# Moving set-up work of a transformer block between GpSimd, ScalarE and VectorE, and its last expert sum but one to VectorE

## The chip, the cores and the metric

The kernel runs on the eight cores of one Trainium2 chip. Each core takes one sequence of 512 tokens with 128 features, and no core waits for another. The metric is the device time of the slowest core, in microseconds. A core has five engines that run side by side and meet only at semaphores: TensorE (PE, matrix products into PSUM), VectorE (DVE), ScalarE (ACT), GpSimd (POOL) and SyncE (SP), which issues the DMAs. SBUF is the working memory and PSUM holds the products.

## The reference

```python
mod = (_silu(L0_c) @ L0_wmod).reshape(L0_c.shape[0], 6, 1, -1)
sa, ca, ga, sb, cb, gb = (mod[:, 0], mod[:, 1], mod[:, 2], mod[:, 3], mod[:, 4], mod[:, 5])
ga = (2 * (ga >= 0) - 1) * jnp.maximum(jnp.abs(ga), 0.25)
gb = (2 * (gb >= 0) - 1) * jnp.maximum(jnp.abs(gb), 0.25)
h = _layernorm(x, axis=-1) * (1 + ca) + sa
x = x + ga * attention(h)
h = _layernorm(x, axis=-1) * (1 + cb) + sb
x = x + gb * experts(h)
```

Attention has 16 heads of 8 features with a causal mask. Queries and keys are a product with rotary angles and a gelu; values come from 32 latents (a product and a gelu). The experts are one shared and 16 routed ones, of which each token weighs 8: `down(silu(gate(h)) * up(h))`, summed with weights. `ga` and `gb` are the two signed gates: a vector of 128 each, kept away from zero by 0.25.

## The kernel before, in words

Everything stays on the core. Tokens are cut into two halves of 256 for attention and experts. The heads lie in four quads of four lanes. A kernel run has these stages.

**Set-up.** Two DMAs bring the tokens and the modulation. TensorE runs products of zeros meanwhile (`keep_warm`, L790). VectorE normalises the tokens: `norm_stats`, three Newton steps for the reciprocal root (L575 to L579), and four `xn` tiles (L584). TensorE transposes them (L803), VectorE applies the modulation to give `hT` (L598), and TensorE makes the query and key products (L808), the latents (L810) and the other modulation rows, the gates among them (L813, L815). Meanwhile GpSimd fills `sel` and a part of `k_stack`, waits for the projection weights, copies the identity into `sel` in six casts (L279) and fills `ckv` and `mcol` (L281, L282). `sel` holds the selector matrices that spread queries and keys over lanes, and its first reader is TensorE at L821.

**Gates.** ScalarE copies the gate rows out of PSUM (L403 to L406); VectorE makes the signed gates from them (`signed_gates`, L603 to L610); GpSimd folds them into the output weights and the residual (L296 to L300) and, piece by piece, into the down weights (`gated_weights`, L314). Between them, ScalarE makes two gelu copies of queries and of keys (L399, L400), and VectorE the low parts (`low_part`, L621).

**Queries, keys, values.** TensorE spreads queries and keys (L821, L822) into two PSUM banks in turn. ScalarE copies queries (L415) and latents (L411). ScalarE and VectorE share the keys (L426, L433, L641).

**Attention.** For each quad: rows of scores for the maxima (L881, L883), maxima on VectorE (L664), a split of them on GpSimd (`split_max`, L328, L330), a turn on TensorE (`maxima`, L892), columns of scores (L911), exponentials on ScalarE (L465), the mask on GpSimd (L337) and the product with values (L928). GpSimd fits in the low parts of the expert weights (`low_weights`, L308).

**Experts.** Each of 34 steps (17 experts, two halves) is six products for gate and up (L990 to L992), a tanh (L490), two VectorE operations (L732, L741), the down product (L1002), a weighing on ScalarE (L505) and a sum on GpSimd (`add_expert`, L350). The last step is added by VectorE straight from PSUM (L780) and stored.

The order of the steps from the first queries on is not written out: `work_orders` builds a graph of steps with planned durations and, per engine, picks the next one by its longest way to the end, corrected by the table `FAVOUR`. The resulting lists are what the engines run in program order. `("warm", n, ...)` steps are products of zeros that the planner puts into planned gaps of TensorE (L1028). What stands ahead of the lists, set-up and gates, is written by hand.

Of the kernel before, what the change touches and what calls it, by code (L numbers as in the profile page):

```python
# [20 lines left out]
NF = NE + 1  # L21
# [57 lines left out]
def adaln_block(nc, x, mod_in, proj_in, trig, wv, late_in, mask, wg, wu, wd, out):  # L79
    with ExitStack() as ctx:  # L80
# [3 lines left out]
        def sem(name):  # L84
            return ctx.enter_context(nc.semaphore(name))
# [106 lines left out]
        act_const, dve_keys, act_gates, dve_gates = sem("act_const"), sem("dve_keys"), sem("act_gates"), sem("dve_gates")  # L192
# [16 lines left out]
        act_th, dve_p, dve_hid, act_ye, pool_sum, dve_out = sem("act_th"), sem("dve_p"), sem("dve_hid"), sem("act_ye"), sem("pool_sum"), sem("dve_out")  # L209
# [59 lines left out]
        def _(pool):  # L269
            pool.memset(sel[:, :, :, :].bitcast(F32), 0.0).then_inc(pool_zero, 1)  # L270
            pool.memset(k_stack[:, 1, :, :].bitcast(F32), 0.0).then_inc(pool_keys, 1)

            pool.wait_ge(pool_zero, 1)
            pool.wait_ge(proj_loaded, 16)
            src = ident.rearrange("p (c g d) -> p g c d", c=LANES, g=QUADS)
# [14 lines left out]
            for r in range(2):  # L290
# [3 lines left out]
            pool.wait_ge(late_loaded, 16)  # L294
            pool.wait_ge(dve_gates, 4)
            pool.tensor_tensor(wo_ga[:, :], late_sb[:, LATE_WO:LATE_BO], gates[:, 0, :], ALU.mult).then_inc(pool_wo, 1)  # L296
            pool.tensor_tensor(bo_ga[:, :], late_sb[:, LATE_BO:LATE_GATE], gates[:, 0, :], ALU.mult).then_inc(pool_wo, 1)
            pool.wait_ge(pool_wo, 2)
            pool.wait_ge(pe_hT, 1)
            pool.tensor_tensor(xb[:, :, :], xt[:, :, :], bo_ga[:, :].rearrange("p (a e) -> p a e", a=1).broadcast_to([P, NT, E]),  # L300
                               ALU.add).then_inc(pool_xb, 1)

# [7 lines left out]
            def gated_weights(j):  # L310
                es = PIECES[j]
                pool.wait_ge(wd_loaded, 16)
                pool.wait_ge(dve_gates, 4)
# [55 lines left out]
            for step in orders["pool"]:  # L369
                if step[0] == "split":  # L370
# [13 lines left out]
        def _(act):  # L384
# [979 lines left out]
```

## Time and profile before

| | |
|---|---|
| time, median of 3 runs | 115.53 us (115.44 to 115.79) |
| time of the profiled execution | 115.75 us |
| its span, slowest core | 114.0 us (cores: 112.9 to 114.0) |
| TensorE busy | 106.2 us (93%) |
| VectorE, ScalarE, GpSimd busy | 83.6, 79.4, 67.6 us |

The span runs from the first to the last instruction of a core. The profiled execution took 1.75 us more than the span of its slowest core. Busy shares are averages over stages with different limits, so each stage has to be read by itself: on TensorE the stage from the attention to the last expert is nearly gapless, and in the set-up it runs products of zeros.

### The profile page before, as it was taken

To read this page: it belongs to the slowest core of one execution; us is meant where nothing else is said; L and a number is where in the kernel's file an instruction comes from. 1 tells how busy PE (TensorE), PEld (TensorE's weight loads), DVE (VectorE), ACT (ScalarE), POOL (GpSimd) and SP (SyncE) were. 2 spreads that over 40 slices of the span, in tenths; PEclk is the share of its full clock that TensorE was granted. 3 is DMA by queue.
4 is the path that set the end of the run, shared out by engine and by line. 5 is a ranking of instruction groups with operands and counts; after the bars stand their busy time and mean duration, and the time that the engine had idled before them with its cause. 6 is when DMAs were issued, how large, how long until landed. Compare 5 with 4: busy or idle time off the path is not lost.

```text
span 114.0 us, 2571 instructions; the slowest of 8 cores (112.9 to 114.0 us)
## 1 busy us (share of the span) xinstructions
PE 106.2 (93%) x871; PEld 77.6 (68%) x871; DVE 83.6 (73%) x224; ACT 79.4 (70%) x181; POOL 67.6 (59%) x108
## 2 busy tenths in 40 slices
PE   6995999899899999999999999999999999999960
PEld 2342435465576556666556878989999998999940
DVE  5488588599987797978995543968787698775842
ACT  5980049899999056772879796399658857888850
POOL 7535088662799979965041424068677736768570
PEclk9999999999999999999999999999999999999999
DMA  1999407960070000000000000000000001000001
GB/s 18 243 260 307 177 0 238 266 278 9 12 172 3 3 6 0 0 0 0 6 0 0 6 0 0 6 0 0 0 3 0 6 3 46 0 0 6 0 0 46
DMA packets 2632, 6.03 MB, mean 53 GB/s; under 512 B 411, under 2 KB 1852, under 8 KB 2236
## 3 DMA queue, kind: packets, MB, share of 16 engines
q1 hardware_dynamic: 2476, 5.75, 17.1%
q8 instruction: 7, 0.11, 0.4%
q10 hardware_dynamic: 144, 0.13, 0.4%
q14 instruction: 5, 0.04, 0.1%
HBM read 5.09 MB, written 0.26 MB: 47 GB/s over the span
## 4 chain that ended last, share of the span: by engine, by line
PE 73%; DVE 13%; ACT 4%; DMA 3%; issue 3%; POOLq 1%; POOL 1%; DVEq 0%; ACTq 0%
PE banks L1002 11%; PE banks L881 11%; PE banks L928 9%; PE banks L990 6%; PE banks L991 6%; PE banks L992 6%; PE banks L911 4%; DMA xt<-in_x 3%; PE banks L808 3%; PE banks L883 3%; PE banks L892 2%; DVE mx L664 2%; DVE hid L741 1%; DVE k_stack L641 1%; DVE xn L584 1%
## 5 line engine op out<-in xcount | busy, mean ns | idle before, releaser
L350 POOL TENSOR_TENSOR xt<-xt,qk 128x256 f32<-128x256 f32 x33 | 24.2, 734 | 16.4 <-ACT qk L505 10.7
L664 DVE TENSOR_REDUCE mx<-banks 128x1 f32<-128x512 f32 (+3 forms) x44 | 25.9, 636 | 4.1 <-PE banks L883 3.9
L465 ACT ACTIVATE probs<-banks 128x768 f32<-128x768 f32 (+1 forms) x24 | 19.9, 886 | 9.0 <-PE banks L911 8.7
L1002 PE MATMUL banks<-wd_raw,hid 128*128 128x128 f32 x136 | 20.9, 283 | 0.6 <-DVE hid L741 0.4
L505 ACT ACTIVATE qk<-banks,comb 128x128 f32<-128x128 f32 x62 | 18.7, 367 | 1.9 <-PE banks L1002 0.7
L732 DVE SCALAR_TENSOR_TENSOR qk<-qk,banks 128x256 f32<-128x256 f32 x34 | 14.1, 417 | 7.9 <-ACT qk L490 7.7
L1002 PEld LDWEIGHTS banks<-wd_raw,hid 128*128 128x128 f32 x136 | 17.6, 190 | 2.5 <-DVE hid L741 1.6
L490 ACT ACTIVATE qk<-banks 128x256 f32<-128x256 f32 x34 | 13.0, 387 | 8.5 <-PE banks L992 5.2
L881 PE MATMUL banks<-k_stack,q_stack 128*128 128x512 f32 (+1 forms) x44 | 18.0, 464 | 0.2 <-DVE mx L664 0.2
L741 DVE TENSOR_TENSOR hid<-qk,banks 128x256 f32<-128x256 f32 x34 | 14.1, 419 | 4.9 <-PE banks L1002 2.7
L337 POOL TENSOR_SCALAR_AFFINE_SELECT probs<-probs 128x512 f32<-128x512 f32 x16 | 9.8, 634 | 9.2 <-ACT probs L465 9.1
L990 PE MATMUL banks<-qk_hi,wg_hi 128*128 128x256 f32 x34 | 11.6, 342 | 0.0
L883 PE MATMUL banks<-mask_sb,identb 128*128 128x128 bf16 (+2 forms) x44 | 11.2, 254 | 0.0
L928 PE MATMUL banks<-probs,vpad 128*32 128x256 f32 (+1 forms) x192 | 11.1, 350 | 0.0
L790 PE MATMUL banks<-zeros 128*128 128x512 bf16 x31 | 9.7, 464 | 1.1 <-DVE zeros L542 1.1
L881 PEld LDWEIGHTS banks<-k_stack,q_stack 128*128 128x128 f32 x44 | 8.5, 193 | 2.5 <-DVE mx L664 1.5
L990 PE MATMUL banks<-qk_hi,wu_hi 128*128 128x256 f32 x34 | 9.5, 280 | 0.0
L992 PE MATMUL banks<-qk_hi,wu_hi 128*128 128x256 f32 x34 | 9.5, 280 | 0.0
L991 PE MATMUL banks<-qk_hi,wu_lo 128*128 128x256 f32 x34 | 9.5, 280 | 0.0
L992 PE MATMUL banks<-qk_hi,wg_hi 128*128 128x256 f32 x34 | 9.5, 279 | 0.0
L991 PE MATMUL banks<-qk_hi,wg_lo 128*128 128x256 f32 x34 | 9.5, 279 | 0.0
L883 PEld LDWEIGHTS banks<-mask_sb,identb 128*128 128x128 bf16 x44 | 4.2, 96 | 6.0 <-issue 3.0
(134 smaller groups left out, 206.6 us busy)
## 6 DMA issues: line engine op xcount, KB each, us to landing
wd_raw<-in_wd SPq DMA_DIRECT2D x1, 1088.0 KB, 10.2
wg_raw<-in_wg SPq DMA_DIRECT2D x1, 1088.0 KB, 7.6
wu_raw<-in_wu SPq DMA_DIRECT2D x1, 1088.0 KB, 9.9
trig_sb<-in_trig SPq DMA_DIRECT2D x1, 512.0 KB, 7.2
k_stack<-trig_sb SPq DMA_DIRECT2D x4, 128.0 KB, 2.4
proj_sb<-in_proj SPq DMA_DIRECT2D x1, 339.0 KB, 6.2
xt<-in_x SPq DMA_DIRECT2D x1, 256.0 KB, 4.0
mod_sb<-in_mod SPq DMA_DIRECT2D x1, 256.0 KB, 7.7
```

The source lines that it names most:

```text
L350: pool.tensor_tensor(y, y, ye[:, n % 2, :], ALU.add).then_inc(pool_sum, 1)
L465: act.activation(probs[h][:, g % 2, pair, b * 2 * HT:b * 2 * HT + wide], banks[:, COL_BANK + 2 * i:COL_BANK + 2 * i + 2, 0:wide], ACT.Exp, ...
L505: ins = act.activation(ye[:, n % 2, cols], b_y(n)[:, cols], ACT.Copy, scale=comb[:, HN * h + t, e - 1:e])
L664: v.tensor_reduce(dst, tile_.rearrange("p (a c) -> p a c", a=dst.shape[1]), AX.X, ALU.max).then_inc(dve_rows, 1)
L741: v.tensor_tensor(hid[:, n % 2, :], th[:, n % 2, :], b_gu(n)[:, HT:2 * HT], ALU.mult).then_inc(dve_hid, 1)
L881: mm(dst, q_stack[:, g, m * P:cols], k_stack[:, g, heads[0]:heads[-1] + 1, 0:cols], start=True, stop=False, skip_group_check=True)
L883: mm(dst[:, :, m * P:cols], identb[:, :], mask_sb[:, :].rearrange("p (a c) -> p a c", a=1).broadcast_to([P, len(heads), P]), start=False, ...
L928: last = mm(b_attn[LANE * c:LANE * (c + 1), HT * gp + q0:HT * (gp + 1)], vpad[:, j, LANES * g + c, :], probs[h][:, g % 2, c, P_AT[h][j]:P_ ...
L990: mm(dst, hi[:, e, :], h2_hi[:, cols], start=(m == 0), stop=False, skip_group_check=True)
L991: mm(dst, lo[:, e, :], h2_hi[:, cols], start=False, stop=False, skip_group_check=True)
L992: last = mm(dst, hi[:, e, :], h2_lo[:, cols], start=False, stop=True, skip_group_check=True)
L1002: last = mm(b_y(n)[:, P * t:P * (t + 1)], hid[:, n % 2, P * t:P * (t + 1)], wd_gb[:, n % NF, :], start=True, stop=True)
```

## The change

On GpSimd the two fills of `ckv` and `mcol` stand ahead of the six casts, and the casts wait until the first normalisation is through. ScalarE no longer touches the gates: VectorE reads them from PSUM, makes half the sign first, the absolute value from it, and scales both gates at the end (seven instructions where there were four). The second low part and the gates become steps of the planned order, and so does GpSimd's fold of the gates (`folded`). The four products of zeros behind the gate rows go. At the end VectorE, not GpSimd, adds the last weighed expert but one. The planner has other favours and starting times, and its lists come out in another order in the attention; the diff shows one line of the table.

```diff
@@ GpSimd, set-up
             pool.memset(sel[:, :, :, :].bitcast(F32), 0.0).then_inc(pool_zero, 1)
             pool.memset(k_stack[:, 1, :, :].bitcast(F32), 0.0).then_inc(pool_keys, 1)
+            pool.memset(ckv[:, :], 1.0).then_inc(pool_ones, 1)
+            pool.memset(mcol[:, :, :].bitcast(F32), 0.0).then_inc(pool_zero, 1)
             pool.wait_ge(pool_zero, 1)
             pool.wait_ge(proj_loaded, 16)
+            pool.wait_ge(dve_ln1, LN1_STEPS)
...
-            pool.memset(ckv[:, :], 1.0).then_inc(pool_ones, 1)
-            pool.memset(mcol[:, :, :].bitcast(F32), 0.0).then_inc(pool_zero, 1)
...
-            pool.wait_ge(dve_gates, 4)
...
+            def folded():
+                pool.wait_ge(late_loaded, 16)
+                pool.wait_ge(dve_gates, 5)
...
@@ ScalarE, set-up
-            act.wait_ge(pe_mods, 2)
-            act.activation(mods[:, 2:3], b_mod2[:, 0:1], ACT.Copy).then_inc(act_gates, 1)
-            act.activation(mods[:, 3:4], b_mod2[:, 1:2], ACT.Copy, bias=1.0).then_inc(act_gates, 1)
-            act.activation(gates[:, :, :], b_gates, ACT.Copy).then_inc(act_gates, 1)
-            act.activation(size[:, :, :], b_gates, ACT.Abs).then_inc(act_gates, 1)
@@ ScalarE, second_norm
+                act.wait_ge(dve_mods, 4)
@@ VectorE, signed_gates
-                dve.wait_ge(act_gates, 4)
-                v.tensor_scalar(sign[:, :, :], gates[:, :, :], 0.0, 2.0, ALU.is_ge, ALU.mult).then_inc(dve_gates, 1)
-                v.tensor_scalar(size[:, :, :], size[:, :, :], 0.25, None, ALU.max).then_inc(dve_gates, 1)
+                dve.wait_ge(pe_mods, 2)
+                v.tensor_copy(mods[:, 2:3], b_mod2[:, 0:1]).then_inc(dve_mods, 1)
+                v.tensor_scalar(mods[:, 3:4], b_mod2[:, 1:2], 1.0, None, ALU.add).then_inc(dve_mods, 1)
+                v.tensor_scalar(sign[:, :, :], b_gates, 0.0, 0.5, ALU.is_ge, ALU.subtract).then_inc(dve_gates, 1)
+                dve.wait_ge(dve_gates, 1)
+                v.tensor_tensor(size[:, :, :], sign[:, :, :], b_gates, ALU.mult).then_inc(dve_gates, 1)
                 dve.wait_ge(dve_gates, 2)
-                v.scalar_tensor_tensor(out=gates[:, :, :], in0=sign[:, :, :], scalar=-1.0, in1=size[:, :, :],
-                                       op0=ALU.add, op1=ALU.mult).then_inc(dve_gates, 1)
+                v.scalar_tensor_tensor(out=gates[:, :, :], in0=size[:, :, :], scalar=0.125, in1=sign[:, :, :],
+                                       op0=ALU.max, op1=ALU.mult).then_inc(dve_gates, 1)
                 dve.wait_ge(dve_gates, 3)
-                v.tensor_scalar(gates[:, 1, :], gates[:, 1, :], 0.5, None, ALU.mult).then_inc(dve_gates, 1)
+                v.tensor_scalar(gates[:, 0, :], gates[:, 0, :], 4.0, None, ALU.mult).then_inc(dve_gates, 1)
+                v.tensor_scalar(gates[:, 1, :], gates[:, 1, :], 2.0, None, ALU.mult).then_inc(dve_gates, 1)
@@ VectorE, set-up: now steps ("low", 1) and ("gates",) of the planned order
-            low_part(1)
-            signed_gates()
@@ VectorE, end
-            dve.wait_ge(pool_sum, n)
+            dve.wait_ge(pool_sum, n - 1)
+            dve.wait_ge(act_ye, n)
+            y = y_sum[:, HN:NT, :].rearrange("p n e -> p (n e)")
+            v.tensor_tensor(y, y, ye[:, (n - 1) % 2, :], ALU.add).then_inc(dve_sum, 1)
+            dve.wait_ge(dve_sum, 1)
@@ TensorE
             last.then_inc(pe_mods, 1)
-            keep_warm(4)
...
-                pe.wait_ge(act_gates, 4)
+                pe.wait_ge(dve_mods, 4)
+                pe.wait_ge(dve_gates, 2)
@@ planner
-    "flat": 23750, "gated_weights": 750, "high_weights": -9500, "keys": 29750, "latents": 6500, "low_weights": -30750,
+    "flat": -15750, "gated_weights": -5500, "high_weights": 5000, "keys": 26750, "low_weights": 250, "queries": 200250,
...
+    low = add("dve", 700, ("low", 1))
+    signed = add("dve", 1750, ("gates",))
+    folded = add("pool", 2200, ("fold",), signed)
...
-    ckv = add("act", 660, ("latents",), ("act", ("queries", 0)))
+    ckv = add("act", 660, ("latents",))
...
+        if n < HALVES * NF - 2:
             summed.append(add("pool", 690, ("sum", n), weighed[n], normed[h]))
...
-    free = dict(pe=0, act=2200, dve=2000, pool=4800, sp=0)
+    free = dict(pe=0, act=300, dve=400, pool=1500, sp=0)
```

GpSimd in the set-up (`sel` the selectors, `ckv` the latents with their row of ones, `mcol` the maxima), before and now:

```order
L270 MEMSET sel 128x2048
L271 MEMSET k_stack 128x2048
L279 CAST sel<-proj_sb 128x16x8 x6
L281 MEMSET ckv 33x512
L282 MEMSET mcol 128x512
L285 ISA
L285 TENSOR_TENSOR probs<-probs 128x512
```

```order
L270 MEMSET sel 128x2048
L271 MEMSET k_stack 128x2048
L273 MEMSET ckv 33x512
L274 MEMSET mcol 128x512
L283 CAST sel<-proj_sb 128x16x8 x6
L286 ISA
L286 TENSOR_TENSOR probs<-probs 128x512
```

The two fills moved ahead of the six casts.

ScalarE from the gelus to the first keys (`q_stack` the queries, `ckv` the latents), before and now:

```order
L399 ACTIVATE qk<-probs 128x512
L400 ACTIVATE qk_hi<-probs 128x512
L403 ACTIVATE mods<-banks 128x1
L404 ACTIVATE mods<-banks 128x1
L405 ACTIVATE gates<-banks 128x256
L406 ACTIVATE mod_sb<-banks 128x256
L415 ACTIVATE q_stack<-banks 128x512 x2
L411 ACTIVATE ckv<-banks,proj_sb 32x512
L415 ACTIVATE q_stack<-banks 128x512 x2
L426 ACTIVATE k_stack<-banks,proj_sb 32x256 x4
```

```order
L402 ACTIVATE qk<-probs 128x512
L403 ACTIVATE qk_hi<-probs 128x512
L408 ACTIVATE ckv<-banks,proj_sb 32x512
L412 ACTIVATE q_stack<-banks 128x512 x4
L423 ACTIVATE k_stack<-banks,proj_sb 32x256 x4
L430 ACTIVATE trig_sb<-banks,proj_sb 128x256 x2
```

The four gate instructions are gone, and the latents stand ahead of all the queries.

GpSimd from the fold of the gates on (L296 to L300 before, L298 to L302 now), into the attention's first splits (`mcol`), low weights (`wg_lo`, `wu_lo`), gated weights (`wd_raw`) and masks (`probs`), before and now:

```order
L300 TENSOR_TENSOR xn<-xt,mod_sb 128x512
L314 TENSOR_TENSOR wd_raw<-wd_raw,gates 128x768
L328 CAST mcol<-mx 128x8
L330 TENSOR_TENSOR mcol<-mx,mcol 128x8
L308 TENSOR_TENSOR wg_lo<-wg_raw,wg_hi 128x768
L328 CAST mcol<-mx 128x8
L330 TENSOR_TENSOR mcol<-mx,mcol 128x8
L308 TENSOR_TENSOR wu_lo<-wu_raw,wu_hi 128x768
L328 CAST mcol<-mx 128x8
L330 TENSOR_TENSOR mcol<-mx,mcol 128x8
L308 TENSOR_TENSOR wg_lo<-wg_raw,wg_hi 128x768
L328 CAST mcol<-mx 128x8
```

```order
L302 TENSOR_TENSOR xn<-xt,mod_sb 128x512
L329 CAST mcol<-mx 128x8
L331 TENSOR_TENSOR mcol<-mx,mcol 128x8
L309 TENSOR_TENSOR wg_lo<-wg_raw,wg_hi 128x768
L315 TENSOR_TENSOR wd_raw<-wd_raw,gates 128x768
L329 CAST mcol<-mx 128x8
L331 TENSOR_TENSOR mcol<-mx,mcol 128x8
L309 TENSOR_TENSOR wu_lo<-wu_raw,wu_hi 128x768
L338 AFFINE_SELECT probs<-probs 128x4x128 x2
L329 CAST mcol<-mx 128x8
L331 TENSOR_TENSOR mcol<-mx,mcol 128x8
L309 TENSOR_TENSOR wg_lo<-wg_raw,wg_hi 128x768
```

The first gated weights moved from ahead of the first split to behind the first low weights, and the first masks now stand ahead of the third split.

## Rows read from the trace of the kernel before

**Rows 1.** The page: busy time of the engines, and the granted TensorE clock by slice.

```profile
PE 106.2 (93%) x871; PEld 77.6 (68%) x871; DVE 83.6 (73%) x224; ACT 79.4 (70%) x181; POOL 67.6 (59%) x108
...
PEclk9999999999999999999999999999999999999999
```

**Rows 2.** Spans of two cores and their granted clock.

```profile
core 1: 113.8 us, clock 1.000
...
core 6: 114.0 us, clock 1.000
```

**Rows 3.** The chain that ended last, by engine.

```profile
PE 73%; DVE 13%; ACT 4%; DMA 3%; issue 3%; POOLq 1%; POOL 1%; DVEq 0%; ACTq 0%
```

**Rows 4.** Timeline, core 6, first normalisation: start, length (us), engine, line, operation, tiles.

```profile
4.82 0.87 DVE L561 BATCH_NORM_STATS2 stats<-xt 128x6 f32<-128x128 f32 x4 [1.67 <-DMA xt<-in_x]
...
7.62 1.48 POOL L279 CAST sel<-proj_sb 128x128 fp32r<-128x128 f32 x6 [3.27 <-DMA proj_sb<-in_proj]
...
8.46 1.96 DVE L584 TENSOR_SCALAR xn<-xt,mv,rstd 128x128 f32<-128x128 f32 x4
9.04 0.52 POOL L281 MEMSET ckv<- 33x512 f32 x1
...
10.92 0.81 DVE L598 TENSOR_SCALAR hT<-banks,mods 128x512 f32<-128x512 f32 x1 [0.50 <-PE banks L803]
```

**Rows 5.** Timeline of core 1, VectorE, the same stretch.

```profile
5.25 0.87 DVE L561 BATCH_NORM_STATS2 stats<-xt 128x6 f32<-128x128 f32 x4 [2.12 <-DMA xt<-in_x]
...
9.09 1.10 DVE L584 TENSOR_SCALAR xn<-xt,mv,rstd 128x128 f32<-128x128 f32 x4
10.70 0.81 DVE L598 TENSOR_SCALAR hT<-banks,mods 128x512 f32<-128x512 f32 x1 [0.50 <-PE banks L803]
```

**Rows 6.** Timeline of core 6, from the gates to the first keys.

```profile
18.06 0.58 PE L821 MATMUL banks<-qk_hi,sel 128*128 128x512 f32 x1
18.09 0.15 ACT L403 ACTIVATE mods<-banks 128x1 f32<-128x1 f32 x1
...
18.29 0.69 DVE L621 TENSOR_TENSOR qk_lo<-qk,qk_hi 128x512 fp32r<-128x512 f32 x1 [0.40 <-ACT qk_hi L400]
...
18.91 1.09 ACT L415 ACTIVATE q_stack<-banks 128x512 fp32r<-128x512 f32 x2
...
19.88 0.66 ACT L411 ACTIVATE ckv<-banks,proj_sb 32x512 f32<-32x512 f32 x1
19.89 0.40 PE L822 MATMUL banks<-qk_lo,sel 128*128 128x512 f32 x1
19.93 0.43 DVE L606 SCALAR_TENSOR_TENSOR gates<-mod_sb 128x256 f32<-128x256 f32 x1
...
20.45 1.05 ACT L415 ACTIVATE q_stack<-banks 128x512 fp32r<-128x512 f32 x2
...
21.84 2.05 DVE L641 TENSOR_SCALAR k_stack<-banks,proj_sb 32x256 fp32r<-32x256 f32 x4 [1.23 <-PE banks L822]
```

**Rows 7.** Timeline of core 6, VectorE, later keys.

```profile
25.31 1.01 DVE L641 TENSOR_SCALAR k_stack<-banks,proj_sb 32x256 fp32r<-32x256 f32 x2
```

**Rows 8.** GpSimd of core 6 in one window: length, busy (count), clock, DMA share, GB/s.

```profile
27.70:51.20 23.50, 20.50 (x29) 1.00 0.10 24
```

**Rows 9.** Timeline of core 6, GpSimd, its first gated weights.

```profile
22.95 1.82 POOL L314 TENSOR_TENSOR wd_raw<-wd_raw,gates 128x768 f32<-128x768 f32 x1
```

**Rows 10.** Timeline of core 6, GpSimd, its first split.

```profile
27.70 0.20 POOL L328 CAST mcol<-mx 128x8 fp32r<-128x8 f32 x1 [2.94 <-DVE mx L664]
```

**Rows 11.** Timeline of core 6, TensorE, before the first turn.

```profile
29.45 0.39 PE L892 MATMUL banks<-q_stack,identr 128*128 128x256 f32 x1 [0.26 <-DVE mx L664]
```

**Rows 12.** Timeline of core 6, the end of the program.

```profile
108.90 1.20 ACT L505 ACTIVATE qk<-banks,comb 128x128 f32<-128x128 f32 x4
...
109.60 1.59 POOL L350 TENSOR_TENSOR xt<-xt,qk 128x256 f32<-128x256 f32 x2 [0.42 <-ACT qk L505]
...
111.22 0.61 DVE L780 SCALAR_TENSOR_TENSOR xn<-banks,comb,xt 128x128 f32<-128x128 f32 x2 [1.41 <-POOL xt L350]
```

More of the change, by code:

```diff
@@ L292, in _ @@
                 pool.memset(v[:, :, r, :, VW * r + DH:VW * r + DH + 1], 1.0).then_inc(pool_ones, 1)
[L294 to L301 removed]
+            def folded():
+                pool.wait_ge(late_loaded, 16)
+                pool.wait_ge(dve_gates, 5)
+                pool.tensor_tensor(wo_ga[:, :], late_sb[:, LATE_WO:LATE_BO], gates[:, 0, :], ALU.mult).then_inc(pool_wo, 1)
+                pool.tensor_tensor(bo_ga[:, :], late_sb[:, LATE_BO:LATE_GATE], gates[:, 0, :], ALU.mult).then_inc(pool_wo, 1)
+                pool.wait_ge(pool_wo, 2)
+                pool.wait_ge(pe_hT, 1)
+                pool.tensor_tensor(xb[:, :, :], xt[:, :, :], bo_ga[:, :].rearrange("p (a e) -> p a e", a=1).broadcast_to([P, NT, E]),
+                                   ALU.add).then_inc(pool_xb, 1)
             def low_weights(j):
@@ L369, in _ @@
             for step in orders["pool"]:
-                if step[0] == "split":
+                if step[0] == "fold":
+                    folded()
+                elif step[0] == "split":
                     split_max(*step[1:])
@@ L743, in _ @@
             for step in orders["dve"]:
-                if step[0] == "row":
+                if step[0] == "low":
+                    low_part(step[1])
+                elif step[0] == "gates":
+                    signed_gates()
+                elif step[0] == "row":
                     row_max(*step[1:])
@@ L1070 @@
 FAVOUR = {
-    "flat": 23750, "gated_weights": 750, "high_weights": -9500, "keys": 29750, "latents": 6500, "low_weights": -30750,
-    "queries": 179000, "sum": 62250, "values": 18000, "weigh": -16000, ("attend", 0): -1000, ("attend", 1): -28750,
-    ("col", 0): 20750, ("col", 1): -16000, ("cols", 0): -79750, ("cols", 1): -41000, ("epilogue", 0): 5750,
-    ("epilogue", 1): 103250, ("exp", 0): -3750, ("exp", 1): -2000, ("experts", 0): 40000, ("experts", 1): 5750,
-    ("mask", 0): -14000, ("mask", 1): 19000, ("route", 0): -2500, ("route", 1): -65000, ("row", 0): -3250, ("row", 1): 250,
-    ("split", 0): 750, ("turn", 0): 4250, ("turn", 1): 12750, ("xs", 0): -1250,
+    "flat": -15750, "gated_weights": -5500, "high_weights": 5000, "keys": 26750, "low_weights": 250, "queries": 200250,
+    "sum": 64000, "values": 45000, "weigh": -1000, ("attend", 0): 500, ("attend", 1): -18750, ("col", 0): 4000,
+    ("col", 1): -4000, ("cols", 0): -61250, ("cols", 1): 2000, ("epilogue", 0): 13500, ("epilogue", 1): 100000,
+    ("exp", 0): 11250, ("exp", 1): -500, ("experts", 0): 37750, ("experts", 1): 7750, ("mask", 0): -38000,
+    ("mask", 1): -2000, ("route", 0): -3250, ("route", 1): -64500, ("row", 0): 2000, ("row", 1): -7000, ("split", 0): -33500,
+    ("split", 1): 6000, ("turn", 0): -750, ("turn", 1): 6250, ("xs", 0): 11000,
 }
@@ L1127, in work_orders @@
         act_q = add("act", 480, ("queries", g), pe_q)
-        pe_k = add("pe", 430, ("keys", g), pe_q)
+        pe_k = add("pe", 430, ("keys", g), pe_q, low)
         act_k = add("act", 720, ("keys", g), pe_k, act_q)
@@ L1132, in work_orders @@
     flat = add("sp", 5000, ("keys",), act_k)
-    ckv = add("act", 660, ("latents",), ("act", ("queries", 0)))
-    pe_v = add("pe", 872, ("values",), ("pe", ("keys", 0)), ckv)
+    ckv = add("act", 660, ("latents",))
+    pe_v = add("pe", 872, ("values",), ("pe", ("keys", 0)), ckv, signed)
     dve_v = add("dve", 660, ("values",), pe_v)
@@ L1144, in work_orders @@
         split.append(add("pool", 1760, ("low_weights", j), split[-1]))
-    gated = [add("pool", 1760, ("gated_weights", j), landed[2]) for j in range(len(PIECES))]
+    gated = [add("pool", 1760, ("gated_weights", j), landed[2], signed) for j in range(len(PIECES))]
     dve_row, splits, turned, pe_turn, done_cols, attended = [], [], [], [], [], {}
```

8 lines of the change are left out of this document (4 added, 4 removed).

## The prediction

> **What bounds the kernel now.** I read the page first: TensorE is busy 93% of the span at full granted clock (2.4 GHz) in every slice [rows 1]. The reader should see that nothing is won from TensorE's clock, and that only the start and the end are left to other engines. The chain of waits says the same: 73% of it is TensorE, 13% VectorE [rows 3]. Then I read the timelines of the stages where the chain isn't TensorE's. In the first normalisation the chain is the DMA of the tokens, VectorE's statistics from 4.82, and the four `xn` from 8.46 to 10.42 [rows 4]. From the gates to the keys it alternates between TensorE and ScalarE [rows 6]. Up to the first turn at 29.45 it runs mainly over VectorE [rows 11], and behind the last products over ScalarE, GpSimd and VectorE [rows 12].
>
> One thing makes the sum easy. Core 6 starts `hT` at 10.92 and ends at 114.0; core 1 starts it at 10.70 and ends at 113.8 [rows 2, 4, 5]. Both need 103.1 us from there. So whatever comes earlier ahead of `hT` comes earlier at the end, on each core by its own amount, and the slowest core is the one that counts.
>
> **Set-up: casts behind the normalisation.** On core 6 the six casts run from 7.62 to 9.10, and the four `xn` take 1.96 us. On core 1 the tokens arrived later, the casts were nearly through, and the same four took 1.10 [rows 4, 5]. The cover is thus an overlap that costs up to 0.86 us and depends on when the tokens land. Undisturbed I take 3.6 us from the first statistics to the first `xn` (core 6 needs 8.46 - 4.82 = 3.64, with its last Newton steps already beside the casts) and 1.61 from there to `hT` (core 1: 10.70 - 9.09), together 5.2. Core 6 needs 10.92 - 4.82 = 6.10 now and gains 0.90. Core 1 needs 10.70 - 5.25 = 5.45 and gains only 0.25, because its Newton steps alone lie beside the casts. After the change the casts run from about the last `xn` on for 1.5 us, beside `hT` and the query products. Their reader is the first query product at 18.06, seven microseconds later, so they delay nothing. If they slowed `hT`, a read from PSUM, the price would be at most what they do to `xn` now, 0.86. The nearest row says nothing: four `k_stack` instructions, reads from PSUM too, take 2.05 us beside GpSimd's work, two take 1.01 with GpSimd idle [rows 6, 7, 9, 10], 0.51 each either way. I take 0.
>
> The fills now stand at about 4.3 to 5.4 (each 0.52 [rows 4]), beside the statistics. No row shows statistics beside a fill. The bounds are 0 and the fills' whole 1.04 us on an early core; but on a late one like core 1, whose statistics start at 5.25, less than 0.2 is left of them. I take 0.
>
> The Trainium skill, page "SBUF — State Buffer", on the shared port pair, says that VectorE and GpSimd share one pair as an exclusive lock, and that only VectorE instructions in a two-port mode or with two SBUF inputs contend for it. By that rule `xn` is locked out for whole instructions, `hT` not at all, and the statistics not at all. The trace agrees for `xn`: 1.96 against 1.10 us [rows 4, 5]. With a plain split of bandwidth in place of the lock, `hT` would be slower as well and the sum 0.86 smaller.
>
> **Gates off ScalarE, zeros off TensorE.** Behind the four zero products the first query product starts at 18.06 [rows 6]. The low part that it needs was done at 17.9 (the second one, at 18.29, shows 0.40 of idle time behind it), so without the zeros it can start at 18.0. ScalarE starts the gate copies at 18.09 and the first query copy at 18.91. Now the latents take the place of the gate copies. They hold ScalarE from 18.09 for 0.57 (20.45 - 19.88, their pitch), so the query copies begin at 18.66, 0.25 earlier. And the third copy, which waited at 20.45 behind the latents, waits only for its product. That product can only be made when the first copy has left its bank; it was ready at 20.29 (19.89 + 0.40), and moves with the first copy to 20.04, the third copy thus to about 20.1. That is 0.35 earlier, and from there copies and products alternate as before. So the first keys come at 21.5 instead of 21.84. I take 0.35; the bounds are 0.25 (the first copy alone) and 0.82 (all the time between 18.09 and 18.91).
>
> The gates must be off VectorE by then. They stand behind the low part, which ends at 18.98. Two one-column copies cost no more than ScalarE's 0.15 each, three instructions of 256 columns 0.43 each (the row at 19.93), two of 128 columns less than that each: at most 18.98 + 0.30 + 5 x 0.43 = 21.4. It fits, by a tenth at worst. GpSimd's fold waits for them and can come up to 0.8 later than before, but its first split is at 27.70 with 2.94 us of idle time ahead of it [rows 10]: hidden. The chain from 21.84 to the first turn then shifts as a whole. The DMA of the expert weights is issued behind the query products, so it moves with `hT` too.
>
> **The new order in the attention.** The counts of changes between the three shapes of products on TensorE are equal in both lists, 44, so nothing is won or lost there. The planned zero products go from 18 to 16, and only a few of these stand where TensorE is the bound: 0.1. From the end of the attention on the TensorE list is the same. What worries me is GpSimd: the first gated weights, 1.82 us, ran in idle time ahead of the first split [rows 9, 10] and now stand behind the first low weights, in the busy stretch. From 27.70 to 51.20 GpSimd is busy 20.50 of 23.50 us [rows 8]. With 1.82 more it is busy 22.3, and 1.2 is left. The masks also move ahead of the third split, so they come early. I take 0, with bounds of -0.4 (a smoother order) and +1.8.
>
> **The end.** GpSimd's last two sums take 1.59 us from 109.60, and VectorE's final pair starts at 111.22 [rows 12]. Now GpSimd does one, until 109.60 + 0.80 = 110.40, and VectorE the other; ScalarE's weighings, 1.20 from 108.90, are through by then (110.10). The price of an addition over 256 columns is 0.43 by the nearest row [rows 6]. So the final pair starts at 110.40 + 0.43 = 110.83, with a few hundredths for the wait 110.86, which is 0.36 earlier. The last down product is done by then. Bounds: 0.2 and 0.5.
>
> **The sum.** Core 6: 114.0 - 0.90 - 0.35 - 0.1 - 0.36 = 112.3. Core 1: 113.8 - 0.25 - 0.35 - 0.1 - 0.36 = 112.7. Core 1 becomes the slowest, so the gain on the slowest core is 1.3 and not 1.7. With the 1.75 us between span and time it is 114.5 against the profiled 115.75. The median of the runs lies 0.22 below the profiled one. The only thing that differed between cores was when their tokens landed, so I think they landed a little earlier there, and take 0.2 off: 114.3 us.
>
> **Rivals.**
> 1. *More from the order.* Ahead of the first turn TensorE waits 0.26 for VectorE [rows 11], and there are zero products beside it. If the order removes such waits, up to 0.7 more is won: 113.6. For it speaks that the first score columns now need only one row step ahead of them; against it that the turn still waits for the same VectorE rows.
> 2. *Set-up gains don't reach the end.* The 103.1 us from `hT` on contain DMAs with times of their own. If one of these ends the waiting in the attention, only the end's 0.36 and some 0.1 are left: 115.1 to 115.3, no change or nearly. Against it speaks that the 103.1 are the same on cores whose `hT` starts 0.22 apart.
> 3. *GpSimd falls behind (slower).* The 1.82 us land on the masks or splits that TensorE waits for. This decides once GpSimd's 1.2 us of slack are in the wrong place, that is if a split or mask is late for its turn or product by more than the 1.3 us gained. In full it costs 1.82: 114.3 + 1.82 = 116.1. For it speaks the moved work; against it the idle 3.0 us in that stretch, and that TensorE shows no wait for GpSimd now.
>
> **Chances.** Forecast 0.66, rival 1 0.14, rival 2 0.10, rival 3 0.10 (a third of which ends within no change or still faster, as it can cost any part of the 1.82). A measurement tells no change from about 0.3%, 0.35 us, on. That gives faster 0.82, same 0.10, slower 0.08. The range reaches from rival 1 (113.6) to rival 2 (115.2); the full backlog stays out.
>
> **What would show it.** In the new profile: the four `xn` take 1.1 us on every core, and `hT` starts 5.2 us behind the first statistics; `hT` still takes 0.81; the first query copy starts 0.25 and the first keys 0.35 earlier relative to `hT`; the final pair starts about 0.75 us behind ScalarE's last weighing. From `hT` to the end all cores need 102.3. The forecast is wrong if that figure stays at 103.1 (rival 2), if TensorE shows waits on GpSimd's split or mask (rival 3), or if the statistics or `hT` grow longer.

## The result

| | before | changed kernel |
|---|---|---|
| median of 8 runs each, taken together | 115.81 us | 115.05 us |
| ratio, with its 95% interval | | 0.9939 (0.9925 to 0.9952) |
| profiled execution | 115.75 us | 114.98 us |
| its span, slowest core | 114.0 us | 113.2 us |

The change makes the kernel 0.7 us faster (0.6%). In some executions a few cores had a lower granted clock (one of the changed kernel's eight, 124.67 us), and no ratio and no single time below counts these. I had forecast 1.2 us below the median then shown. The profiled execution came 0.77 us earlier than that of before, where the prediction's sum had 1.45.

The page of the changed kernel: busy time of the engines, and the chain by engine.

```profile
span 113.2 us, 2561 instructions; the slowest of 8 cores (112.5 to 113.2 us)
...
PE 105.0 (93%) x865; PEld 77.1 (68%) x865; DVE 83.7 (74%) x228; ACT 79.2 (70%) x177; POOL 67.2 (59%) x107
...
PEclk9999999999999999999999999999999999999999
...
PE 59%; DVE 16%; ACT 7%; issue 6%; POOL 5%; DMA 4%; POOLq 1%; DVEq 0%; ACTq 0%
```

TensorE is still busy 93% at full clock, as in [rows 1]. What is new is in the last line: beside TensorE the chain has GpSimd at 5% and "issue" at 6%, where [rows 3] has 1% and 3%.

To find the 0.77 us I cut the span where the same instruction stands in both kernels, on every core (starts read from the timelines; a turn is TensorE's step `maxima`, which brings the split maxima to the queries, and the gate products are the first of the experts):

| stretch, us | before | changed |
|---|---|---|
| first statistics to `hT` | 5.45 (core 1), 6.10 (core 6) | 5.12 on every core |
| start of `hT`, latest core | 10.92 | 10.12 |
| `hT` to first query product | 7.14 | 7.11 |
| from there to the first keys | 3.78 | 3.58 |
| to the first turn | 7.61 | 7.61 |
| first turn to first gate product | 33.17 | 33.77 |
| first gate product to the last three up products | 45.3 | 45.33 |
| from there to VectorE's final pair | 3.32 | 2.91 |
| `hT` to the end, all cores | 103.1 | 103.1 |

Behind `hT` three stretches are shorter, by 0.64 us together, and the attention takes 0.60 of that back. So the last line hasn't moved, and the whole net gain is the earlier `hT`.

The set-up of core 4, the slowest: start, length, engine, line, operation, tiles, and in brackets the idle time before it and its releaser.

```profile
4.28 0.52 POOL L273 MEMSET ckv<- 33x512 f32 x1
...
4.75 0.52 POOL L274 MEMSET mcol<- 128x512 f32 x1
4.99 0.87 DVE L559 BATCH_NORM_STATS2 stats<-xt 128x6 f32<-128x128 f32 x4 [1.85 <-DMA xt<-in_x]
...
8.51 1.11 DVE L582 TENSOR_SCALAR xn<-xt,mv,rstd 128x128 f32<-128x128 f32 x4
...
9.78 1.48 POOL L283 CAST sel<-proj_sb 128x128 fp32r<-128x128 f32 x6 [4.51 <-DVE xn L582]
...
10.12 0.81 DVE L596 TENSOR_SCALAR hT<-banks,mods 128x512 f32<-128x512 f32 x1 [0.50 <-PE banks L812]
```

The four `xn` take 1.11 us, against 1.96 in [rows 4]. The statistics beside a fill take 0.87 and `hT` beside the casts 0.81, both as before: the two costs that the prediction had set to 0 are 0.

From the gates to the first keys:

```profile
17.23 0.47 PE L829 MATMUL banks<-qk_hi,sel 128*128 128x512 f32 x1 [0.48 <-DVE qk_lo L624]
17.29 0.67 ACT L408 ACTIVATE ckv<-banks,proj_sb 32x512 f32<-32x512 f32 x1
...
17.54 0.40 PE L830 MATMUL banks<-qk_lo,sel 128*128 128x512 f32 x1
...
17.97 1.09 ACT L412 ACTIVATE q_stack<-banks 128x512 fp32r<-128x512 f32 x2
...
19.39 1.09 ACT L412 ACTIVATE q_stack<-banks 128x512 fp32r<-128x512 f32 x2 [0.33 <-PE banks L830]
...
20.81 1.52 DVE L642 TENSOR_SCALAR k_stack<-banks,proj_sb 32x256 fp32r<-32x256 f32 x3 [0.86 <-PE banks L830]
```

The first query copy starts 7.85 behind `hT` (before: 18.91 - 10.92 = 7.99), the first keys 10.69 (before: 10.92). In front of the second pair of copies ScalarE waits 0.33 for TensorE.

The last turn of the attention, where GpSimd enters the chain:

```profile
60.89 0.20 POOL L329 CAST mcol<-mx 128x8 fp32r<-128x8 f32 x1 [2.69 <-DVE mx L665]
...
61.18 0.42 DVE L693 TENSOR_TENSOR qk_hi<-hT,qk_hi 128x256 fp32r<-128x256 f32 x1 [0.35 <-ACT qk_hi L475]
61.18 0.49 POOL L331 TENSOR_TENSOR mcol<-mx,mcol 128x8 fp32r<-128x8 f32 x1
...
61.81 0.36 PE L900 MATMUL banks<-q_stack,identr 128*128 128x256 f32 x1 [0.20 <-POOL mcol L331]
```

The second half of the split takes 0.49 us here; at the other seven turns of this core it takes 0.21. It starts together with a VectorE operation that reads two SBUF tiles, and TensorE's turn waits for it.

The end:

```profile
108.50 1.20 ACT L503 ACTIVATE qk<-banks,comb 128x128 f32<-128x128 f32 x4
...
109.20 0.73 POOL L351 TENSOR_TENSOR xt<-xt,qk 128x256 f32<-128x256 f32 x1 [0.42 <-ACT qk L503]
...
109.96 0.42 DVE L784 TENSOR_TENSOR xt<-xt,qk 128x256 f32<-128x256 f32 x1 [0.55 <-POOL xt L351]
110.42 0.61 DVE L789 SCALAR_TENSOR_TENSOR xn<-banks,comb,xt 128x128 f32<-128x128 f32 x2
```

The final pair starts 1.92 behind the start of ScalarE's last weighings, against 2.32 in [rows 12].

### The profile page after: what moved, and what is told of

It reads as the page before. It is cut to its first block, busy times and chain, and to the rows that moved or that the text cites. A ratio compares the mean times of both kernels' runs of the same rounds, so it can differ in the third digit from the quotient of the medians.

```text
span 113.2 us, 2561 instructions; the slowest of 8 cores (112.5 to 113.2 us)
## 1 busy us (share of the span) xinstructions
PE 105.0 (93%) x865; PEld 77.1 (68%) x865; DVE 83.7 (74%) x228; ACT 79.2 (70%) x177; POOL 67.2 (59%) x107
## 4 chain that ended last, share of the span: by engine, by line
PE 59%; DVE 16%; ACT 7%; issue 6%; POOL 5%; DMA 4%; POOLq 1%; DVEq 0%; ACTq 0%
PE banks L889 11%; PE banks L1010 8%; PE banks L936 8%; PE banks L998 4%; PE banks L919 4%; PE banks L1000 4%; PE banks L999 4%; DMA xt<-in_x 4%; PE banks L891 3%; DVE mx L665 2%; ACT qk L503 2%; PE banks L900 2%; DVE qk L733 1%; DVE hid L742 1%; DVE k_stack L642 1%
## 5 line engine op out<-in xcount | busy, mean ns | idle before, releaser
L351 POOL TENSOR_TENSOR xt<-xt,qk 128x256 f32<-128x256 f32 x32 | 23.5, 735 | 16.7 <-ACT qk L503 10.7
L799 PE MATMUL banks<-zeros 128*128 128x512 bf16 x27 | 8.0, 445 | 1.1 <-DVE zeros L540 1.1
```

Source lines behind the costliest of these rows:

```text
L351: pool.tensor_tensor(y, y, ye[:, n % 2, :], ALU.add).then_inc(pool_sum, 1)
```

## The experiments

The question was where the gain had gone: one part of the change at a time, then the single waits of the new order.

**The parts of the change, each alone.** The changed code with the lists of before. The lists were written out as a table; latents, low part, gates and fold stand ahead as in the changed kernel, and the last sum is dropped.

```diff
-        orders = work_orders()
+        orders = ORDERS
```

> The changed kernel, but every engine runs the planned steps of the attention and the experts in the order of the kernel before (with the low part, the gates and the fold ahead of them, latents first, and the last GpSimd sum left to VectorE). Theory A, the new order of the attention costs the 0.6 us: first turn to first gate product 33.2 us instead of 33.8, hT to end 102.5 instead of 103.1, and a ratio of about 0.989 to the kernel before. Rival B, the 0.6 comes from the code ahead of the lists (later gates and fold, DMAs with times of their own): 33.8 and 103.1 stay, ratio 0.994 as with the full change.

Measured: 114.93 us median of 8, ratio 0.9937 (0.9914 to 0.9961); `hT` to the end 102.7 us; first turn to first gate product 33.36. So the changed lists cost 0.41 us in this stretch against the old ones with the same code. The whole time doesn't show it: the ratio is that of the changed kernel (0.9939), as rival B had it, with an interval of 0.24% to each side. It is the stretch, the same within 0.1 us on all eight cores of either kernel, that decides for theory A. But 33.36 is still 0.19 more than before, with the same lists. The place of that 0.19 is a ScalarE exponential that starts late. Its row in this kernel, core 4, and then in the kernel before, core 6 (column in brackets: idle time ahead of it):

```profile
42.78 1.51 ACT L462 ACTIVATE probs<-banks 128x768 f32<-128x768 f32 x2 [1.00 <-PE banks L919]
```

```profile
43.33 1.51 ACT L465 ACTIVATE probs<-banks 128x768 f32<-128x768 f32 x2 [0.67 <-PE banks L911]
```

The idle time is 1.00 against 0.67, though the wait is the same: 0.33 us in which nothing that the trace records holds ScalarE. At this instruction the idle time is 0.97 to 1.00 on all eight cores.

The mirror image: the code of before with the changed lists, latents and gates where they were.

> The kernel before, with the order of the changed kernel in the attention and nothing else. Theory A: first turn to first gate product 33.8 us instead of 33.2, hT to end 103.7, ratio about 1.005. Rival B: 33.2 and 103.1 as in the kernel before, ratio 1.000.

Measured: 116.21 us median of 10, ratio 1.0040 (1.0022 to 1.0059), first turn to first gate product 33.71, `hT` to the end 103.7. The new order alone makes the kernel slower by 0.5 us. This is nearly all of the change's loss, 0.54 of 0.60 us in the stretch, shown by itself.

The fills first and the casts behind the normalisation, nothing else:

```diff
+            pool.memset(ckv[:, :], 1.0).then_inc(pool_ones, 1)
+            pool.memset(mcol[:, :, :].bitcast(F32), 0.0).then_inc(pool_zero, 1)
...
+            pool.wait_ge(dve_ln1, LN1_STEPS)
```

> The kernel before, with only the two fills ahead of the six casts and the casts behind the normalisation. Theory A, the whole gain of the change is what this gives the slowest core: xn four in 1.1 us and hT 5.13 us behind the first statistics on every core, hT to end 103.1 as before, ratio about 0.994 (0.7 us). Rival C, as the forecast had it, the core whose tokens land last sets the time and was hardly disturbed: ratio 0.998 (0.25 us).

Measured: 115.08 us median of 9, ratio 0.9952 (0.9934 to 0.9969); statistics to `hT` 5.13 us on all cores; `hT` to the end 103.2. The set-up alone gives 0.5 us on the whole time, between the two theories. Rival C's 0.25 is not quite what the forecast had: its sum took 0.25 for core 1 itself, but 114.0 - (113.8 - 0.25) = 0.45 for the slowest core, and that is near the 0.5.

The last sum on VectorE, nothing else:

```diff
-            dve.wait_ge(pool_sum, n)
+            dve.wait_ge(pool_sum, n - 1)
+            dve.wait_ge(act_ye, n)
+            v.tensor_tensor(y, y, ye[:, (n - 1) % 2, :], ALU.add).then_inc(dve_sum, 1)
```

> The kernel before, with only the last sum but one on VectorE. Theory A: the final pair starts 0.41 us earlier behind the last gate product, hT to end 102.7. Rival D, part of the 0.41 belongs to other edits: less than 0.3 earlier. Were GpSimd's extra sum hidden, nothing would move.

Measured: the stretch ahead of the final pair 2.91 us instead of 3.32, `hT` to the end 102.7 (before 103.1). It gives 0.41 and all of it reaches the end.

**The late exponential.** The kernel with the old lists, and four one-column activations on unused data in ScalarE's idle time of the set-up:

```diff
+            for k in range(4):
+                act.activation(eg1[:, 0, k:k + 1], cs_cols[:, 0:1], ACT.Gelu)
```

> The changed kernel with the old lists (as e1_old_lists) and four one-column activations more in ScalarE's idle set-up, in place of the four gate instructions that the change took out. In e1_old_lists the first exponential of the last quad of the first half started 0.37 us after its wait was passed, and the kernel before shows 0.06 there. Theory F, ScalarE's instruction stream stalls at a fixed count of instructions, which the four removed ones moved into a busy stretch: the 0.37 goes, first turn to first gate product falls from 33.36 to 33.18 us, hT to end from 102.74 to 102.55, ratio about 0.990. Rival G, the delay comes from the data or the timing of other engines, which the filler doesn't touch: 33.36 and 102.74 stay.

Measured: 114.62 us median of 9, ratio 0.9913 (0.9886 to 0.9940), first turn to first gate product 33.2 (33.36 without), `hT` to the end 102.6. The same exponential, core 2, has its old idle time again (second row; the first is the one that stands four ScalarE activations ahead of it):

```profile
34.45 0.86 ACT L464 ACTIVATE probs<-banks 128x768 f32<-128x768 f32 x1
...
41.86 1.51 ACT L464 ACTIVATE probs<-banks 128x768 f32<-128x768 f32 x2 [0.67 <-PE banks L921]
```

```profile
DMA packets 1, 0.01 MB, mean 20 GB/s; under 512 B 0, under 2 KB 0, under 8 KB 0
...
q14 instruction: 1, 0.01, 5.3%
```

```profile
DMA packets 0, 0.00 MB, mean 0 GB/s; under 512 B 0, under 2 KB 0, under 8 KB 0
```

The Trainium skill, page "Runtime: NRT & Kernel Launch", section "Instruction fetch mechanics", says that each engine's instructions are streamed in blocks and that crossing a block boundary is mostly hidden. The place that moves by as many instructions as were added agrees with blocks. If the packets are the crossing, it was hidden in one kernel and cost about 0.33 us on ScalarE in the other. That the added instructions move it is shown; that the fetch itself is the cause is what the rows suggest, as no row says for which engine a packet is. This is also the fastest kernel of the study, ahead of both kernels compared here. Its interval overlaps that of the changed kernel, but its 102.6 us from `hT` to the end, against 103.1 on all cores, says that the half microsecond is real.

The changed kernel has the late exponential too, on all eight cores, with 1.04 or 1.05 us of idle time; the code of before with the same lists has 0.73 there. Core 4 of the changed kernel:

```profile
41.42 1.51 ACT L462 ACTIVATE probs<-banks 128x768 f32<-128x768 f32 x2 [1.05 <-PE banks L919]
```

In this order it costs TensorE nothing: counted from the first turn, its products up to the last turn start within 0.03 us of those of the old code with the changed lists. So the late exponential is no part of the 0.60, and it explains why the two exchanges of lists differ. On the new code (0.41) the old lists carry 0.15 for it, on the old code (0.54) neither list has it.

**The single waits of the new order.** The changed kernel, with the eighth row step of the last quad ahead of the transposition of the second normalisation, as before the change:

```diff
+    ('row', 1, 3, 7)
     ('h2T', 0)
-    ('row', 1, 3, 7)
     ('cols', 1, 2, 1)
```

> The changed kernel with one move of its new TensorE list undone: the last row tile of the attention (row 1 3 7) stands ahead of the features of the second normalisation again, not behind them. Theory A1, 0.28 of the attention's loss stands at the last turn, because the row's maximum, and so GpSimd's split, came too late and ran beside VectorE's low part: first turn to first gate product 33.5 instead of 33.77 us, and GpSimd's second split instruction 0.21 instead of 0.49 us. Rival: the row itself was only moved, its time comes back elsewhere, 33.77 stays.

Measured: 115.75 us in one execution, on a core whose tokens came late (statistics at 5.78). First turn to first gate product 33.62, which is 0.15 less where the theory had 0.27, and the slow split takes 0.22 again. Whether the split was slow for being late or for its company, this run can't tell; the run with an added wait below can.

```profile
61.78 0.22 POOL L331 TENSOR_TENSOR mcol<-mx,mcol 128x8 fp32r<-128x8 f32 x1
```

A row step moved between the third turn and its columns, to cover ScalarE's copy:

```diff
     ('row', 1, 0, 3)
+    ('row', 1, 0, 4)
     ('cols', 0, 2, 0)
-    ('row', 1, 0, 4)
```

> The changed kernel with one more row tile (row 1 0 4) between the third turn of the first half and the score columns that need ScalarE's copy of it. Theory A2, the new order leaves only one row tile beside the copy and TensorE waits about 0.35 us for ScalarE there: columns no longer wait, and first turn to first gate product 33.45 instead of 33.77 us. Rival: the next wait, on masks or maxima, takes its place: 33.65 or more.

Measured: 115.23 us, stretch 33.80: no gain. My theory fell as I had posed it. The row step that I moved takes over the PSUM bank of that turn, so it waits for the very copy that it was to cover: ahead of it the timeline has 0.26 us of idle time that ScalarE's copy ended.

The changed kernel, and VectorE's two-input operation waits until GpSimd's last split is through:

```diff
+                dve.wait_ge(pool_mcol, 2 * HALVES * QUADS)
```

> The changed kernel with one added wait: VectorE's low part of the second normalisation (two inputs from SBUF) starts only when GpSimd's last split is done. Theory L, the split's second instruction took 0.49 instead of 0.21 us because VectorE's instruction held the port that both share: it takes 0.21 again, and first turn to first gate product falls by 0.2 to 0.27, to 33.5 us, although nothing was moved and VectorE waits longer. Rival A1 (the split is simply late because its row is): no more than 0.05 gained, or a loss, as VectorE's low part ends later.

Measured: 115.09 us in one execution, stretch 33.58, which is 0.18 less, `hT` to the end 103.0. Core 7:

```profile
61.46 0.21 POOL L331 TENSOR_TENSOR mcol<-mx,mcol 128x8 fp32r<-128x8 f32 x1
61.71 0.43 DVE L694 TENSOR_TENSOR qk_hi<-hT,qk_hi 128x256 fp32r<-128x256 f32 x1 [0.59 <-POOL mcol L331]
...
61.83 0.39 PE L901 MATMUL banks<-q_stack,identr 128*128 128x256 f32 x1
```

VectorE's 0.43 us start 0.25 after the start of the split's second half now, not with it, and the turn no longer waits for GpSimd. An added wait made the stretch shorter by what the meeting had cost: 0.18 of the 0.60. The 0.15 of the moved row is the same meeting avoided in another way, and doesn't add to it.

The changed kernel with the first gated weights ahead of GpSimd's first split, as before:

```diff
+    ('gated_weights', 0)
     ('split', 0, 0)
     ('low_weights', 0)
-    ('gated_weights', 0)
```

> The changed kernel with one edit: the two 1.82 us additions of the expert weights stand ahead of GpSimd's first split again, as before. The change had moved them behind it, and with that GpSimd has 22.1 us of work in the 23.2 us between 27.6 and 50.8. Theory B, that GpSimd's backlog is a part of the 0.6 us by which the attention grew (first turn to first gate product 33.77 us in the changed kernel, 33.17 before): with 1.8 to 3.6 us less queued in GpSimd after the first split the stretch falls by 0.2 us or more, to 33.55 or less. Rival, that only single places cost (ScalarE's copy that no product hides at the third turn, and the mask that meets VectorE's two-input operation at the last turn): the stretch stays within 0.1 of 33.77.

Measured: 33.74 to 33.83 us on the eight cores, as in the changed kernel (115.84 us in one execution, one core with late tokens, statistics at 5.72). The edit moved one operation of 1.82 us, not two as the expectation says. GpSimd's backlog costs nothing, though GpSimd is nearly full in the changed kernel. The row of GpSimd's window in the changed kernel, core 4 (length, busy):

```profile
27.60:50.80 23.20, 22.13 (x29) 1.00 0.10 24
```

[Rows 8] had 20.50 busy. The extra work has used up the slack, as forecast, but nobody waited longer.

The third turn ahead of the attention products, so that these cover ScalarE's copy:

```diff
+    ('turn', 0, 2)
     ('attend', 0, 0, 0)
     ('attend', 0, 0, 1)
-    ('turn', 0, 2)
```

> The changed kernel with one edit in TensorE's list: the third turn of the first half stands ahead of the two attention products of quad 0, and no longer behind them, so that these products cover ScalarE's copy of the turned mask between the turn and the columns (row to columns 0.73 us in the changed kernel, where 0.44 is the least). Theory A, that an uncovered copy there costs about 0.3 us: first turn to first gate product falls from 33.77 to 33.45 to 33.55. Rival: the wait only moves, to the attention product that comes later or to GpSimd's work behind it, and the stretch stays within 0.1 of 33.77.

Measured: 115.23 us, stretch 33.75: no gain. The covered wait is gone, and the rows show what took its place. TensorE in the changed kernel, core 4, then in this one, core 6 (PEld is the weight load, which starts with its product where nothing ran before):

```profile
36.06 0.39 PE L900 MATMUL banks<-q_stack,identr 128*128 128x256 f32 x1
...
36.45 0.44 PE L889 MATMUL banks<-k_stack,q_stack 128*128 128x512 f32 x1
...
37.18 0.45 PE L919 MATMUL banks<-qm_stack,k_stack 32*128 32x256 f32 x8 [0.21 <-ACT qm_stack L441]
```

```profile
35.32 0.19 PEld L900 LDWEIGHTS banks<-q_stack,identr 128*128 128x128 f32 x1 [0.18 <-DVE mx L665]
...
35.81 0.86 PE L936 MATMUL banks<-probs,vpad 128*32 128x256 f32 x16
...
36.59 0.51 PE L889 MATMUL banks<-k_stack,q_stack 128*128 128x512 f32 x1
...
37.10 0.45 PE L919 MATMUL banks<-qm_stack,k_stack 32*128 32x256 f32 x8
```

From row step to columns it is 0.51 us now and was 0.73, so 0.22 is won. But the turn, come forward, waits for VectorE's maximum to free its PSUM bank: 0.61 us behind the row step ahead of it, where the attention product came after 0.51. And the attention product behind the turn comes after 0.49, where the row step came after 0.39. That is 0.20 lost. From the row step ahead of the moved group to the columns it takes 2.41 us in one order and 2.40 in the other.

**The stretch from the gates to the keys.** The old lists, and ScalarE's latents between the second and third query copies, as before:

```diff
-    ('latents',)
     ('queries', 0)
     ('queries', 1)
+    ('latents',)
```

> The changed kernel's code with the lists of before (first hidden state column to first query product 7.1, first query product to first keys 3.58, first turn to first gate product 33.36 us), with one edit: ScalarE makes the copy of the latents between the query copies 1 and 2 again, and not ahead of all. If the place of the latents' copy gave what the stretch from first query product to first keys lost (3.78 to 3.58), the stretch comes back to 3.75 or more here. If it was the moved gate read and low part on VectorE that gave it, it stays at 3.58 to 3.62 here.

Measured: first query product to first keys 3.67 us on all cores (3.58 with the latents first, 3.78 before). The place of the latents gives 0.09, less than either theory had.

```profile
17.48 1.09 ACT L412 ACTIVATE q_stack<-banks 128x512 fp32r<-128x512 f32 x2 [0.58 <-PE banks L830]
```

This is ScalarE on core 4. The first query copy starts 7.84 behind `hT` here, as with the latents first: ScalarE waits 0.58 us for TensorE's product, and the latents only fill that gap.

The changed kernel with the four zero products back:

```diff
+            keep_warm(4)
```

> The changed kernel with one edit: the four zero products behind the gate rows, which the change removed, are back. I had counted their removal into the 0.35 us of the gates. If it gave what I had booked, the stretch from the hidden state to the first query product grows from 7.11 us by 0.1 or more. If the low part of the queries sets the start of the query products in both kernels, it grows by 0.05 or less, to 7.14 as before, and the whole time doesn't change by more than 0.1.

Measured (one execution, 115.6 us): `hT` to first query product 7.14 us, as expected; but first query product to first keys 3.69, so the keys come 0.14 us later in all. I had looked for the cost at the start of the product alone. It is in its length too:

```profile
17.17 0.58 PE L830 MATMUL banks<-qk_hi,sel 128*128 128x512 f32 x1
...
17.59 0.39 PE L831 MATMUL banks<-qk_lo,sel 128*128 128x512 f32 x1
...
18.02 1.09 ACT L412 ACTIVATE q_stack<-banks 128x512 fp32r<-128x512 f32 x2 [0.15 <-PE banks L831]
```

Right behind zero products the second product starts 0.42 us after the first; with TensorE idle for 0.48 us ahead of it, as above, after 0.31. With 0.03 from the start that is the 0.14. And 0.14 + 0.09 = 0.23 is all that the stretch gained.

## Where the prediction was right and where it was wrong

By its own steps, for the profiled execution, in us. The set-up term is what is left of the sum's 1.45 when the other three are taken off, about 0.65: 0.2 because core 1 and not core 6 becomes the slowest, core 1's own 0.25, and 0.2 for the tokens.

| term | forecast | measured |
|---|---|---|
| set-up, slowest core, with the 0.2 for the tokens | -0.65 | -0.80 |
| gates, zeros, latents | -0.35 | -0.23 |
| order in the attention | -0.1 | +0.60 |
| the end | -0.36 | -0.41 |

**The step that failed is "The new order in the attention".** It took 0 for the order and 0.1 off for fewer zeros; the runs show +0.60, inside its bounds of -0.4 and +1.8 and far from the value taken. This 0.7 is the whole miss: the other terms came out 0.08 better together. Its counts were true but not enough. The changes between shapes are equal in number (44), but what a step costs depends on its neighbours. I set the start-to-start times of each named step in the changed kernel (core 4) against the same steps under the old lists (the padded kernel, core 2):

| us after the first turn | products | products of zeros |
|---|---|---|
| 0 to 5 | +0.44 | -0.18 |
| 5 to 9 | +0.53 | -0.08 |
| 9 to 16 | -0.16 | -0.22 |
| 16 to 24 | +0.14 | 0 |
| 24 to the first gate product | +0.06 | 0 |

The sum is +1.01 - 0.48 = +0.53. The other 0.07 is between the padded kernel (33.23 on this core) and the kernel before (33.16). The planned zeros did shrink, from 1.03 to 0.55 us, but the steps of products grew by twice as much. That the zeros had only filled gaps in which TensorE had to wait anyway is the likely reason, and wasn't tested by itself. The meeting's 0.18 (an operation with two SBUF inputs on VectorE beside the last split) is in the last row, beside savings of as much at changes of shape. Most of the loss lies in the first nine microseconds, where each turn, its copy on ScalarE and the maxima on VectorE follow each other closely. What is shown: the order costs 0.5 (0.54 on the old code, 0.53 against the padded kernel, and 0.41 where the old lists carry the late exponential); 0.18 is the meeting of split and two-input operation. The remaining 0.35 is located, not explained by one cause, and stays open: the two attempts to lift its largest single wait only moved it to another. The last 0.06, between the exchanged lists on the old code (33.71) and the changed kernel (33.77), is a worse meeting: with those lists on the old code the split's second half takes 0.42 to 0.43 us, in the changed kernel 0.48 to 0.50, and the 0.06 appears at the last turn, which waits for it.

**The set-up term was about right, in part by luck.** "Undisturbed 5.2 us" came out as 5.12 on every core, and `hT` kept its 0.81. The latest `hT` of the changed kernel's profiled execution comes 0.80 earlier, but its latest statistics start at 4.99, not at 5.25 as before. With tokens as late as then, `hT` would have started at 5.25 + 5.12 = 10.37, 0.55 earlier; the other 0.25 is luck with the tokens. The nine runs with the set-up edit alone gave 0.5, where the forecast had 0.45 before its 0.2 for the tokens. Before, a core of middling arrival with the full overlap was the slowest, so the whole gains more than core 1 does. A core with truly late tokens gains only 0.3, and two single executions above (115.75 and 115.84) show such a core, with statistics at 5.78 and 5.72.

**Gates, zeros, latents: right place, wrong engine.** I had the first query copy 0.25 earlier, because ScalarE no longer made the gates. It came 0.14 earlier, all from the zeros; the ScalarE time was in the shadow of TensorE's products, which wait for the low part. The third copy "that waited behind the latents" gave 0.09.

**The end** was 0.05 better than its sum: GpSimd's one addition took 0.73, not 0.80.

**The rivals.** Rival 1, more from the order, is out: the order cost time, and ahead of the first turn TensorE waits 0.27 us for VectorE, as before (0.26). Rival 3, GpSimd's backlog, is out: with the work moved back the stretch stays. Its mark, a TensorE wait on GpSimd's split, did appear, but from a collision of 0.3 us and not from the queue. Rival 2 gave as its mark that `hT` to the end stays at 103.1. It did, and yet rival 2 is wrong: with the old order the same gains bring it to 102.6. A mark on a sum can't tell gains that never arrived from gains that another stage used up.

## What to carry to other kernels

When a change reorders the bounding engine, don't book the order at zero because the counts are equal: exchange the lists alone, and read each step's start-to-start time against the same step in the old order. Read gains by stage, from one anchor instruction to the next; a sum that stays still can hide 0.6 us won and 0.6 us lost. And where cores differ only in when their data lands, ask which core is slowest now and why, since an overlap that punishes the early cores makes the gain of removing it larger than on the late one.

## What the runs showed of the hardware that I had not expected

- With four instructions fewer ahead of it on ScalarE, a later, unrelated exponential starts 0.33 us late, and four dummy instructions undid it. With the old lists that shortened the stretch from 33.36 to 33.2 us, and an 8 KB packet of the instruction queue went from behind this exponential to behind the one four activations ahead. In the changed kernel the same exponential is late and TensorE loses nothing by it.
- GpSimd's addition of 128x8 took 0.49 us instead of 0.21 when it started with a VectorE operation with two SBUF inputs (0.42 us), and 0.21 when that one was held back. The Trainium skill, page "SBUF — State Buffer", on the shared port pair, has this as an exclusive lock for exactly such operations. The trace agrees: the addition grew by 0.28, more than its own length of 0.21, where a plain split in halves would at most double it. It also ended 0.07 us behind the VectorE operation on all eight cores (61.67 against 61.60 on core 4). With the changed lists on the old code it started 0.07 behind that operation, took 0.42 to 0.43, and ended 0.07 behind it again.
- The first query product, right behind zero products, has its successor start 0.42 us later (both kernels with the zeros); behind 0.48 us of idle time, 0.31 later. Keeping TensorE busy was here 0.11 us dearer than letting it wait, at full granted clock either way.
